# A recommendation tower on one core: who copies three late sets, and in which order ScalarE and TensorE do their last work

**Profiler page.** How to read it: one execution, slowest core, us unless ns; L and a number is a source line. 1 busy time by engine, 2 the same in 40 slices (tenths; PEclk the granted TensorE clock), 3 DMA queues, 4 the chain that set the end, 5 groups by cost and what they waited for, 6 DMA issues and landing times.

```text
span 123.3 us, 3852 instructions
## 1 busy us (share of the span) xinstructions
PE 111.4 (90%) x1588; PEld 94.0 (76%) x1588; DVE 94.8 (77%) x224; ACT 83.0 (67%) x204; POOL 77.5 (63%) x78
## 2 busy tenths in 40 slices
PE   5999898999999999999998897999999899735993
PEld 5986465878888888888977787897989689734890
DVE  3459989999999979989187999989978999723001
ACT  4078991995959979797756887559565867552222
POOL 2797888788787888888878787877777780000000
PEclk9999999999999999999999999999999999998599
DMA  3999887969788594992112221222222220000000
GB/s 55 369 404 361 296 279 207 388 164 318 274 250 346 137 352 82 336 335 67 45 43 68 49 68 48 64 49 53 61 53 59 51 68 23 5 0 0 0 0 1
DMA packets 8035, 17.96 MB, mean 146 GB/s; under 512 B 3153, under 2 KB 3921, under 8 KB 7890
## 3 DMA queue, kind: packets, MB, share of 16 engines
q1 hardware_dynamic: 5282, 12.93, 29.7%
q0 software_dynamic: 2304, 4.72, 14.5%
q10 hardware_dynamic: 432, 0.07, 0.3%
HBM read 17.45 MB, written 0.00 MB: 142 GB/s over the span
## 4 chain that ended last, share of the span: by engine, by line
PE 75%; DVE 18%; issue 3%; ACT 3%; POOL 0%; POOLq 0%; DVEq 0%
PE hidden_ps L632 19%; PE gram_ps L632 15%; PE hidden_ps L699 9%; DVE pairs L438 8%; PE gram_ps L686 7%; PE turned L618 5%; PE hidden_ps L594 5%; DVE one_hot L401 4%; PE turned L699 4%; DVE emb_t L357 3%; PE hidden_ps L716 3%; DVE low L408 2%; PE hidden_ps L723 2%; PE gram_ps L673 2%; PE gram_ps L769 1%
## 5 line engine op out<-in xcount | busy, mean ns | idle before, releaser
L341 POOL DMA_INDIRECT rows<-table_dram,row_idx x72 | 76.8, 1066 | 23.5 <-issue 21.3
L401 DVE TENSOR_SCALAR one_hot<-hot_id,numbers_sb 128x1024 fp32r<-128x1024 int32 (+1 forms) x56 | 35.0, 683 | 3.0 <-DMA hot_id<-hot_ids_dram 1.7
L541 ACT COPY pairs<-gram_ps 32x64 f32<-32x64 f32 x128 | 26.1, 204 | 12.6 <-PE gram_ps L686 4.9
L438 DVE COPY_PREDICATED pairs<-behind_sb,gram_ps 32x64 f32<-32x64 int32 x128 | 28.8, 225 | 5.3 <-ACT pairs L541 2.9
L483 ACT CAST high<-whole 128x1024 fp32r<-128x1024 f32 x14 | 14.3, 1048 | 11.7 <-DMA whole<-hot_tables_dram 4.6
L408 DVE TENSOR_TENSOR low<-whole,high 128x1024 fp32r<-128x1024 f32 x14 | 17.0, 1218 | 2.3 <-ACT high L483 2.3
L686 PE MATMUL gram_ps<-emb_t 128*32 128x32 f32 x1024 | 15.1, 199 | 2.7 <-DVE emb_t L357 0.7
L686 PEld LDWEIGHTS gram_ps<-emb_t 128*32 128x32 f32 x1024 | 12.7, 109 | 5.3 <-issue 4.7
L632 PE MATMUL hidden_ps<-one_hot,high 128*128 128x512 f32 x49 | 15.8, 402 | 0.0
L632 PE MATMUL hidden_ps<-one_hot,low 128*128 128x512 f32 x49 | 15.4, 393 | 0.0
L357 DVE COPY emb_t<-turned 128x384 f32<-128x384 f32 (+3 forms) x20 | 13.5, 761 | 2.0 <-PE turned L618 1.8
(11 more groups left out here) (66 smaller groups left out, 120.1 us busy)
## 6 DMA issues: line engine op xcount, KB each, us to landing
whole<-hot_tables_dram SPq DMA_DIRECT2D x14, 512.0 KB, 5.2
hot_id<-hot_ids_dram SPq DMA_DIRECT2D x6, 512.0 KB, 4.0
rows<-table_dram,row_idx POOLq DMA_INDIRECT x72, 3.5
w_sb<-w_dram SPq DMA_DIRECT2D x1, 1024.0 KB, 5.2
hot_id<-hot_ids_dram SPq DMA_DIRECT2D x2, 256.0 KB, 3.2
w_sb<-w_dram SPq DMA_DIRECT2D x1, 512.0 KB, 8.0
parts_sb<-spread_high SPq DMA_DIRECT2D x4, 32.0 KB
parts_sb<-spread_low SPq DMA_DIRECT2D x4, 32.0 KB
```

Of the source, the lines that this page charges most:

```text
L341: pool.indirect_dma_start(rows[:, place * GATHERS + k, :], None, table, bass.IndirectOffsetOnAxis(row_idx[:, u * GATHERS + k:u * GATHERS + ...
L401: nc.vector.tensor_scalar(one_hot_of(j, c, n), hot_id[j % 2][:, 0:n], numbers_sb[:, c:c + 1], None, ALU.is_equal).then_inc(one_hot_ready, 1)
L438: last = nc.vector.copy_predicated(dst, mask.broadcast_to([QUAD, CHUNKS, tile[3]]), src)
L541: last = nc.scalar.copy(dst, src)
```

**Old kernel.**

| what | value |
|---|---|
| time, median of 3 runs | 124.87 us (124.85 to 125.18) |
| the profiled execution | 125.12 us, span 123.3 us |
| busy share of the span | PE 90%, DVE 77%, ACT 67%, POOL 63% |
| granted TensorE clock, mean | 0.986 of full speed |
| chain that ended last, by engine | PE 75%, DVE 18%, issue 3%, ACT 3% |

**Computes.**

```python
e = jnp.stack([tbl_f[ids[:, f]] for f in range(32)], axis=1)   # 512 x 32 x 128
dot = jnp.einsum('bnd,bmd->bnm', e, e)
z = dot[:, iu, ju]                                             # 496 pairs, iu < ju
h = jnp.concatenate([z, dense_ctx], axis=1)                    # 512 x 512
h = jnp.maximum(h @ W_top1 + b_top1, 0.0)                      # 512
h = jnp.maximum(h @ W_top2 + b_top2, 0.0)                      # 256
y = h @ W_top3                                                 # 1
```

**Change tried.** Three of the copies out of `turned` (sets 19, 21 and 22, with the last columns of 22, the "middle") go from DVE to ACT. ACT does `move(8)`, the second half of the last block, ahead of `hidden2(2)`, the third unit's layer-two relu. PE does `layer3(2)`, which stood between the first and second tile of the last unit's layer one, after the last unit's layer two. For this the last unit has its own `last_h2` in SBUF and its own PSUM for its answer, and the copy of the third unit's answer goes from ACT to DVE.

```diff
-SCALAR_SETS = range(N_EARLY)
+SCALAR_SETS = (*range(N_EARLY), 19, 21, 22)
...
+        last_h2 = sb("last_h2", [P, M2, UNIT])
...
+        last_y_ps = turned[0][0:1, 0:UNIT // BLOCK, :].rearrange("p f s -> p (f s)")
...
-            copy_sets(18, 19, 20)
+            copy_sets(18, 20)
             choose(5)
-            copy_sets(21, 22)
-            copy_middle(nc.vector.tensor_copy, 22).then_inc(middle_copied, 1)
             choose(6)
...
                 dve.wait_ge(last_h2_done, m + 1)
-
-                dve.wait_ge(y_done, last_unit)
-                nc.vector.tensor_scalar(h2[:, m, :], last_h2_ps[m], b2_sb[:, m:m + 1], 0.0, ALU.add, ALU.max
+                nc.vector.tensor_scalar(last_h2[:, m, :], last_h2_ps[m], b2_sb[:, m:m + 1], 0.0, ALU.add, ALU.max
                                         ).then_inc(last_h2_high, 1)
+            dve.wait_ge(y_done, last_unit)
+            nc.vector.tensor_copy(y[:, (last_unit - 1) * UNIT:last_unit * UNIT], y_ps).then_inc(y_ready, 1)
...
-            def result(v):
+            def result(v, src=y_ps):
                 act.wait_ge(y_done, v + 1)
-                nc.scalar.copy(y[:, v * UNIT:(v + 1) * UNIT], y_ps).then_inc(y_ready, 1)
+                nc.scalar.copy(y[:, v * UNIT:(v + 1) * UNIT], src).then_inc(y_ready, 1)
...
             result(0)
+            copy_sets(19)
             move(5)
             hidden2(1)
             move(6)
+            copy_sets(21, 22)
+            copy_middle(nc.scalar.copy, 22).then_inc(middle_copied, 1)
             result(1)
             hidden1(2)
             move(7)
+            move(8)
             hidden2(2)
-            move(8)
...
-                if m == 0:
-                    result(2)
             act.wait_ge(last_h2_done, 1)
-            nc.scalar.activation(h2[:, 0, :], last_h2_ps[0], ACT.Relu, bias=b2_sb[:, 0:1]).then_inc(last_h2_low, 1)
-            result(last_unit)
+            nc.scalar.activation(last_h2[:, 0, :], last_h2_ps[0], ACT.Relu, bias=b2_sb[:, 0:1]).then_inc(last_h2_low, 1)
+            result(last_unit, last_y_ps)
...
-            layer1(last_unit, last_h1_ps, range(1), tile_done=last_h1_done)
-            layer3(2)
-            layer1(last_unit, last_h1_ps, range(1, M1), tile_done=last_h1_done)
+            layer1(last_unit, last_h1_ps, tile_done=last_h1_done)
...
+            layer3(2)
             for k in range(M2):
                 pe.wait_ge(last_h2_high if k else last_h2_low, max(k, 1))
-                last = nc.tensor.matmul(y_ps, w3_sb[:, k:k + 1], h2[:, k, :], start=(k == 0), stop=(k == M2 - 1))
+                last = nc.tensor.matmul(last_y_ps, w3_sb[:, k:k + 1], last_h2[:, k, :], start=(k == 0), stop=(k == M2 - 1))
```

**Effect.** Run time went down by 4.3%.

The kernel after takes 119.87 us (median of 4 runs, 119.80 to 120.04) against 125.03 us for the kernel before on the same chip: a ratio of 0.9574, 95% interval 0.9522 to 0.9626, or 5.16 us less. The profiled execution of the kernel after took 119.80 us, with a span of 118.0 us and a granted clock of 1.00 from end to end.

What follows compares the result with a forecast made beforehand. The prediction took the end as bound by ACT's program order, not by a busy engine. Its terms, 2.65 + 2.4 + 0.3 - 0.1 = 5.25 us saved, gave 119.6 us; it predicted 119.7 us, range 118.9 to 120.9.

Steps and rivals of the forecast that it cites:

- The shorter wait: Ahead of the last unit's layer one: with ACT's move first, it starts about 2.65 us earlier, PE idle some 0.6 us.
- The clock: In the last unit's layer one: PE at full clock, four tiles in 4.05 us instead of 6.43, 2.4 us gained.
- Layer three at the end: Unit three's layer three, 0.5 to 0.6 us, in PE's wait for the last relu: overruns it by some 0.1 us.
- The copies: At the second unit's layer three: DVE freed of about 2.2 us, choosing earlier, PE's 0.34 us wait goes: 0.3 us.
- The path on which the change was feared to be slower: ACT's three copies make PE wait for set 22 and the late moves, clock falls: 125.5 us; slower had chance 0.03.

**Why the prediction came out right, and where a step missed.**

The main cause of the 5.16 us is the order of two calls on ACT. ACT runs its program in order, so the move of the last half block stood behind a relu that waited 2.07 us for PE's layer two, although the half block's products were finished at about 107.07 us, as layer two began. DVE's choosing and then PE's last layer one had to wait for that move, PE stood idle for 3.24 us, and behind the idle it ran a while at half its clock. With those two calls alone swapped in the kernel before, the time fell from 124.99 to 120.56 us, 4.43 us, of which the traces show 4.17 us in the wait and the layer one behind it; with them alone swapped back in the changed kernel it rose from 119.87 to 123.95 us. The Trainium skill says in "PSUM — Partial Sum Buffer", section "Engine vs sequencer instructions", that the queue of ScalarE is strictly first in, first out; the trace agrees, with those 2.07 us of ACT's wait ahead of work that was ready.

- **The shorter wait**: with the move first, PE was to start the last unit's layer one 2.65 us sooner, after an idle of about 0.6 us. Measured: 2.62 us less from gram part 8 (the last half block) to layer one, idle 0.61 us. Right.
- **The clock** was forecast to give 2.4 us: the last layer one, with the third unit's layer three still in it before and out of it after, was to shrink from 6.43 to 4.05 us. Measured by the starts of the rows: from 6.27 to 4.05 us, 2.22 us. That was two gains under one name, and the runs part them. With the wait kept in the kernel before, but filled with products that nobody reads, the clock stayed at 1.00 and the stretch fell to 4.71 us: 1.56 us are the clock's. The other 0.66 us, from 4.71 to 4.05, are layer three's leaving. The size was read a little too large because the end of the 6.43 us was taken from the chain of waits, which enters the last layer two at 118.71 us, while its row in the timeline starts at 118.55.
- **Layer three at the end**, moved into PE's wait for the last relu, was forecast to overrun that wait by 0.1 us. Measured: the stretch from the start of the last layer two to the end of the last copy grew by 0.08 us. Right.
- **The copies** were forecast to bring 0.3 us, because the choosing of block six ends earlier and ACT reaches the second unit's relu sooner, so that PE's wait of 0.34 us ahead of its layer three goes. This step missed, and that its size came out near was luck: with the three sets back on DVE the changed kernel took 120.24 us, 0.37 us more, 0.25 us of it between the transposes of sets 18 to 20 and gram part 8. The choosing did end earlier, but PE's wait did not go; it is 0.31 us in the kernel after. Its prices were off too: DVE was freed of 1.93 us instead of 2.2, and ACT paid 0.85 us for set 19 and 1.28 us for the others instead of 0.93 and 1.8.

What took the place of the missed step can be read from the chain of waits of the kernel after in that stretch (start, length, what was on the chain; the lines left out are 14 more copies of ACT's move and short gaps):

```profile
92.21 0.82 PE turned L619 x6
...
93.05 0.85 ACT emb_t L359
93.90 0.04 ACT pairs L541
...
97.06 0.20 ACT pairs L541
...
97.29 0.64 ACT h L547 x2
...
97.96 0.60 PE hidden_ps L724 x4
```

In the kernel before this chain went over DVE's three copies (2.17 us) and its choosing before it came to ACT. Now DVE is out of it, but ACT has the copy of set 19 (0.85 us) and then 16 moves of part 5 (the sixth block) ahead of the relu, and is the engine that holds PE up. The copy stands ahead of these moves in ACT's order, so they started 1.54 us behind the start of the transposes instead of 0.42. DVE's relief was real, but ACT's slack in this stretch, two waits of 1.10 and 1.09 us before, was used up: from the copy to the relu it now works without a wait. What was taken from one engine was put on the next one of the same chain. From the transposes to that layer three it takes 5.87 us before and 5.82 after, so only 0.05 us came there.

The rest came at the start of the third unit's layer one, for which DVE must have chosen part 5. These are DVE's choosing and PE's rows, first before, then after (the row of 32 holds parts 5 and 6, 16 instructions each):

```profile
95.20 3.86 DVE L438 COPY_PREDICATED pairs<-behind_sb,gram_ps 32x64 f32<-32x64 int32 x16
...
99.21 1.13 PE L699 MATMUL hidden_ps<-pairs,w_sb 128*128 128x128 f32 x8
```

```profile
94.27 7.83 DVE L440 COPY_PREDICATED pairs<-behind_sb,gram_ps 32x64 f32<-32x64 int32 x32
...
97.96 0.60 PE L724 MATMUL hidden_ps<-h,biases_w_sb 128*1 128x128 f32 x4 [0.31 <-ACT h L547]
...
98.77 1.06 PE L700 MATMUL hidden_ps<-pairs,w_sb 128*128 128x128 f32 x8
```

Before, layer one started 0.15 us after the choosing of part 5 had ended, and it did so (0.14 to 0.15 us) in all four kernels with the copies on DVE; after, the choosing was past part 5 about 0.6 us ahead of it. That layer one starts 6.79 us behind the transposes before and 6.63 after, its second tile 7.82 and 7.58, gram part 7 behind it 11.31 and 11.04. So nearly all of the 0.27 us is there by the second tile. That it was the wait for this choosing is read from the traces, not tried by itself.

The path on which the change was feared to be slower, with ACT's three copies making PE wait for set 22 and for the late moves, so that the clock falls there and the time ends at 125.5 us, did not come about: ACT waited 0.24 us for PE ahead of the third unit's first relu, so it had the three copies behind it by then.

One small remainder stays. With the swap alone the kernel took 120.56 us, and with the whole change but ACT's copies 120.24 us, 0.32 us less, while layer three's new place is worth 0.58 us in their traces (0.66 less 0.08). The other 0.26 us arise ahead of the stretch in which the two differ: their transposes of sets 18 to 20 start at 91.95 and 92.21 us, after the same work. Why, stays open.

**What to carry to other kernels.**

Where an engine works in program order, look at each of its waits for work that is already ready behind it: here 2.07 us of ACT's waiting, and the relu behind it, cost PE 2.62 us and then its clock, and two swapped lines gave them back. The idle of 3.24 us was paid twice, as the wait and as slow products after it, while idles of 0.61 to 0.79 us left the granted clock at 1.00; so count both when a wait of that length is to be removed. Where it wasn't removed, products whose result nobody reads gave back 1.6 us. Before moving work from a full engine to one that looks idle, check that the second isn't the next link of the same chain.

**What the runs showed of the hardware that was not expected.**

The same idle of 3.24 us brought the low clock at a different moment. In the kernel before the work behind the idle began at full clock: the four products of the first tile, eight instructions, took 1.28 us, and cut into stretches of 0.2 us the granted clock is 1.00 up to 113.0 us, 0.82 in the next and 0.50 from 113.2 us on, about 0.85 us into the work. The second tile took 2.08 us. In the changed kernel with the old order of the two calls it fell while PE still stood idle: it is 1.00 from 110 to 111 us, 0.80 from 111.0 to 111.6 and 0.50 from there on, and PE's work began at 111.70. There the first tile took 2.05 us and the second 1.65. So the fall stands at no fixed place behind the idle, and can come ahead of the work; yet it cost nearly the same, 1.56 us in one and 5.51 less 4.05, 1.46 us, in the other (from the start of layer one to the start of layer two).

The granted clock of 0.70 that the kernel before shows from 112.2 to 114.5 us is a mean over a stretch that holds fast and slow products. The Trainium skill, in "TensorE: Matmul & The Clock Gate", section "What's actually happening", says that the trace events of this gate show half and full rate only, nothing between. The traces agree: cut short, all stretches of these two kernels' ends have 1.00, which is 2.4 GHz, or 0.50, which is 1.2 GHz, but for those in which the clock changes. The 0.51 of the kernel before, up to 116.6 us, lies nearly all between the fall and the recovery.
